# Spreads, clearings, waits and orders at the two ends of a two-layer attention kernel

## The edit

- V's bias is spread over its tile by ScalarE ahead of its other work, not by VectorE, and the third buffer of the values is cleared by GpSimd, not by VectorE.
- V's bias of layer 1 is projected once at the start and put into the residual of the batches that VectorE turns; before, a matmul added it to each of the last two. The order of the weights in memory follows.
- GpSimd adds the summed bias to group 0's rows one step later, and so on for each group.
- Batch 30's values no longer wait for batch 29 to be normalised; they stand behind unit 1's turn, and the output projection of group 14's first half stands ahead of that turn. Behind batch 31 the turns and the residual change places with batch 30's turn.
- Unit 3 of batch 20 is turned into another bank, ahead of batch 19's values.
- Group 14's output is scaled by ScalarE and stored ahead of the last two batches, not by VectorE and behind them.

Declarations, the new numbering of the weights and the host's list of them are left out:

```diff
@@ -153,7 +154,7 @@
                 return D_ps[1] if late(n) or n == 0 else S_ps[0]
-            return D_ps[1] if r == 3 and late(n) else E_ps
+            return D_ps[1] if r == 3 and late(n + 1) else E_ps
@@ -201,7 +202,7 @@
             load_w(W_V, 1, s_w_v)
-            load_w(W_G, 2, s_w_go)
+            load_w(W_G, 3, s_w_go)
             load_mask(1)
@@ -222,13 +223,12 @@
                     store(G - 5)
-            for G in range(NG - 5, NG - 2):
+            for G in range(NG - 5, LAST_G):
                 store(G)
...
                 sp.dma_start(out[:, at:at + 128], y_out[:, LAST_G % 2, half(b)]).then_inc(s_out[LAST_G % 2], 16)
-            store(NG - 2)
             for par in range(2):
@@ -263,7 +263,7 @@
                     pe.wait_ge(s_vaug, G + 1)
-                if by_dve(n - 1):
+                if 0 < n <= NB:
                     pe.wait_ge(s_on, n)
@@ -287,16 +287,16 @@
                     pe.wait_ge(s_exp, UN * n - 1 if late(n - 1) else UN * n)
+                if r == 3 and n == LATE - 1:
+                    pe.wait_ge(s_y, NORM_IN_D0 - NG0)
                 if r == 1 and n == 0:
                     pe.wait_ge(s_tT, 2)
-                elif r == 1 and n == LATE:
-                    pe.wait_ge(s_y, NORM_IN_D0 - NG0)
                 elif r == 1 and late(n):
...
                 if r == 3:
-                    pe.wait_ge(s_exp, UN * n + (2 if late(n) else 3))
+                    pe.wait_ge(s_exp, UN * n + (2 if late(n + 1) else 3))
                 for i in range(UH):
@@ -470,11 +470,8 @@
-            def with_bias(out, g, b):
-
-                pe.wait_ge(s_bv, 2)
+            def residual(out, g, b):
                 mm(out, ident[:], x3b_all[:, g, half(b)], start=True, stop=False)
-                mm(out, bv_wide[:, 1], W(W_O1), start=False, stop=False)
@@ -483,8 +480,10 @@
                 pe.wait_ge(s_w_go, 16)
-                pe.wait_ge(s_bv, 1)
-                mm(O_ps[:, half(2)], bv_wide[:, 0], W(W_O), start=True, stop=True).then_inc(s_bo, 1)
+                pe.wait_ge(s_bv, 2)
+                for k, w_o in enumerate((W_O, W_O1)):
+                    last = mm(O_ps[:, half(2 + k)], bv_wide[:, k], W(w_o), start=True, stop=True)
+                last.then_inc(s_bo, 1)
@@ -566,17 +565,15 @@
                     o_back(n - 3)
                 turn(n - 1, 2)
-                if n > LATE:
-                    turn(n - 1, 3)
+                turn(n - 1, 3)
                 if n == LAST:
                     turn_xn2(m - 4)
                 values(n - 2)
-                if n == LATE:
-                    turn(n - 1, 3)
                 if n == LAST:
                     turn(n, 0)
+                    attn_out(NG - 2)
+                    turn(n, 1)
                     values(n - 1)
-                    turn(n, 1)
                     return
                 if odd:
@@ -600,18 +597,17 @@
             turn(LAST, 2)
+            of_29 = sum_at(NG - 2)[:, half(1)]
+            residual(of_29, LAST_G - 1 - NG0, 1)
+            turn(LAST, 3)
             o_turn(LAST - 1)
-            attn_out(NG - 2)
-            of_29 = sum_at(NG - 2)[:, half(1)]
-            with_bias(of_29, LAST_G - 1 - NG0, 1)
-            turn(LAST, 3)
             attn_out_turned(LAST - 2, of_29, s_OP)
             values(LAST, (0,))
...
             attn_out_30()
             pe.wait_ge(s_exp, UN * N)
-            with_bias(last_sum(1), LAST_G - NG0, 1)
+            residual(last_sum(1), LAST_G - NG0, 1)
             turn_xn2(NG - 4)
             turn_xn2(NG - 3)
@@ -717,10 +713,8 @@
                 if any_group(G):
-                    if G < RV - 1:
+                    if G < RV:
                         act.wait_ge(s_ones, 2 * G + 2)
-                    elif G == RV - 1:
-                        act.wait_ge(s_ones2, 2)
                     else:
@@ -736,6 +730,8 @@
             def start():
+                for k, n in enumerate((BV, BV1)):
+                    A(bv_wide[:, k], ident[:], ACT.Identity, bias=col(n), scale=0.0).then_inc(s_bv, 1)
                 xn_out(0)
@@ -786,8 +782,8 @@
                     xn2_out(m - 4)
                     exps(n, 0)
+                    exps(n, 1)
                     o_out(n - 1)
-                    exps(n, 1)
                     return
                 o_out(n - 2)
@@ -814,6 +810,7 @@
             xn2_out(NG - 3)
             norm_b(NG - 2)
+            xn2_out(NG - 2)
             y_last(0)
             y_last(1)
@@ -950,13 +947,6 @@
-            def y_whole():
-                G = NG - 2
-                dve.wait_ge(s_R2, G + 1)
-                dve.wait_ge(s_y, G - NG0)
-                dve.wait_ge(s_out[G % 2], 16 * ((G - NG0) // 2))
-                V.tensor_scalar(y_out[:, G % 2], norm_at(G), col(GAM), col(BET), ALU.mult, ALU.add).then_inc(s_y, 1)
-
             def sum_x3(g):
@@ -981,6 +971,9 @@
                 dve.wait_ge(s_rows, 16)
                 dve.wait_ge(s_bo, 1)
+
+                V.tensor_copy(bias_o1[:, 0], rep[:, R_BO1])
+                V.tensor_tensor(bias_o1[:, 1], O_ps[:, half(3)], rep[:, R_BO1], ALU.add)
                 V.tensor_tensor(bias_og[:], O_ps[:, half(2)], rep[:, R_BO], ALU.add).then_inc(s_bsum, 1)
                 dve.wait_ge(s_bsum, 1)
@@ -998,12 +991,6 @@
                 stats_of_x(1)
-                V.memset(v_aug[:, RV - 1], 0.0).then_inc(s_ones2, 1)
-                dve.wait_ge(s_ones2, 1)
-                V.memset(v_aug[:, RV - 1, :, :, :, HD], 1.0).then_inc(s_ones2, 1)
-                dve.wait_ge(s_ident, 2)
-                for k, n in enumerate((BV, BV1)):
-                    V.tensor_scalar(bv_wide[:, k], ident[:], 0.0, col(n), ALU.mult, ALU.add).then_inc(s_bv, 1)
                 k_first_out(0, D_ps[1][:, half(0)])
@@ -1087,7 +1074,6 @@
             norm_last(1)
-            y_whole()
@@ -1131,6 +1117,8 @@
                 pool.wait_ge(s_xn, g + 1)
+                if g == 0:
+                    pool.wait_ge(s_bsum, 2)
                 xs = x_all[:, 2 * g:2 * g + 2]
@@ -1142,7 +1130,8 @@
                 pool.wait_ge(s_x3, g + 1)
-                G_.tensor_tensor(grouped(x3b_all[:, g]), grouped(x3[:, g % 2]), per_row(rep[:, R_BO1]), ALU.add).then_inc(s_x3b, 1)
+                G_.tensor_tensor(grouped(x3b_all[:, g]), grouped(x3[:, g % 2]), bias_o1[:] if by_dve(NB + 2 * g + 1) else per_row(rep[:, R_BO1]), ALU.add
+                                 ).then_inc(s_x3b, 1)
@@ -1157,7 +1146,7 @@
                 mask_bias(0)
-                for ring in range(RV - 1):
+                for ring in range(RV):
                     G_.memset(v_aug[:, ring], 0.0).then_inc(s_ones, 1)
@@ -1174,8 +1163,8 @@
                 subtract(n, 3)
-                if first_layer(m) and m > 0:
-                    biased_x(m)
+                if first_layer(m - 1):
+                    biased_x(m - 1)
@@ -1191,9 +1180,6 @@
                 subtract(n, 3)
-                if n == 1:
-                    pool.wait_ge(s_bsum, 2)
-                    biased_x(0)
```

More of the change, by code:

```diff
@@ L32 @@
 R_BO, R_BG, R_B2, R_BO1, NREP = 0, 1, 2, 3, 4
-W_K, W_Q, W_V, W_G, W_O, W_1, W_2, W_Q1, W_K1, W_V1, W_O1, W_O1T, NW = 0, 1, 2, 3, 4, 5, 9, 13, 14, 15, 16, 17, 18
+W_K, W_Q, W_V, W_G, W_O, W_O1, W_1, W_2, W_Q1, W_K1, W_V1, W_O1T, NW = 0, 1, 2, 3, 4, 5, 6, 10, 14, 15, 16, 17, 18
 def build(nc, x, ctxT, mask, w, vecs, rows, out):
@@ L47, in build @@
         s_vecs, s_rows, s_vec_ready = sem("vectors_loaded"), sem("rows_loaded"), sem("vectors_scaled")
-        s_ident, s_zero, s_ones, s_ones2 = sem("ident_made"), sem("kbd_zeroed"), sem("v_aug_set"), sem("v_aug_2_set")
+        s_ident, s_zero, s_ones = sem("ident_made"), sem("kbd_zeroed"), sem("v_aug_set")
         s_S, s_max, s_sub = sem("scores_ready"), sem("max_ready"), sem("max_subtracted")
@@ L83, in build @@
         bias_og = sb("bias_og", [128, 128])
+        bias_o1 = sb("bias_o1", [128, 2, 128])
         expo = sb("expo", [128, 2])
@@ L1239, in _laid_out @@
     turned = lambda a: a.reshape(2, 4, 2, 8, -1).transpose(1, 0, 2, 3, 4).reshape(128, -1)
-    side = [by_head(Wk.T), by_head(Wq.T), Wv.T, Wg.T, turned(Wo.T), W1.T, W2.T.reshape(4, 128, 128).transpose(1, 0, 2).reshape(128, 512),
-            by_head(Wqkv[:128].T), by_head(Wqkv[128:256].T), Wqkv[256:].T, Wo1.T, turned(Wo1.T)]
+    side = [by_head(Wk.T), by_head(Wq.T), Wv.T, Wg.T, turned(Wo.T), Wo1.T, W1.T, W2.T.reshape(4, 128, 128).transpose(1, 0, 2).reshape(128, 512),
+            by_head(Wqkv[:128].T), by_head(Wqkv[128:256].T), Wqkv[256:].T, turned(Wo1.T)]
     bk0 = by_head(bk)[0]
```

## The computation

```python
# layer 0 (x, context, mask: 16 batches of 128x128, float32)
t = layer_norm(x, g1, be1)
x = x + attn(t, t, mask, Wq, bq, Wk, bk, Wv, bv) @ Wo.T + bo
x = x + (context @ Wg.T + bg)
t = layer_norm(x, g2, be2)
x = x + relu(t @ W1.T + b1) @ W2.T + b2
# layer 1: queries from x, keys and values from the context, no mask
o = attn(x, context, None, Wq1, bq1, Wk1, bk1, Wv1, bv1)   # softmax(q k / sqrt(8)) v
out = layer_norm(o @ Wo1.T + bo1 + x, gamma, beta)
```

## The kernel as it stood

| what | before |
|---|---|
| time, median of 3 runs | 231.41 us (231.2 to 231.5) |
| time of the profiled execution | 231.37 us |
| its span | 229.5 us |
| TensorE matmuls busy | 215.3 us (94%) |
| GpSimd busy | 178.1 us (78%) |
| VectorE busy | 176.4 us (77%) |
| ScalarE busy | 143.7 us (63%) |
| granted TensorE clock | 0.994 |

### Profiler output for the unedited kernel

The page is one execution under the profiler, slowest core; times in us unless marked ns, Lnnn a source line. Parts: engine busy times, 40 slices in busy tenths (PEclk is TensorE's granted clock), DMA queues, the critical chain, the costliest instruction groups (busy, mean ns, idle before and its releaser), DMA issues.

```text
span 229.5 us, 7365 instructions
## 1 busy us (share of the span) xinstructions
PE 215.3 (94%) x2370; PEld 165.4 (72%) x2370; DVE 176.4 (77%) x1301; ACT 143.7 (63%) x314; POOL 178.1 (78%) x229
## 2 busy tenths in 40 slices
PE   6797988999999999999999999999999999999781
PEld 6575666777798777977779777786677777777560
DVE  3897888978788786985859855676678887888672
ACT  2565558576685767755666557766666586866441
POOL 3689989897979979797795966777877878789911
PEclk9999999999999999999999999999999999999997
DMA  6207172000000000000000000000000101000002
GB/s 190 75 19 220 40 220 106 16 1 26 0 3 24 3 23 4 4 23 1 26 0 3 24 3 16 11 3 27 3 24 9 40 16 34 20 31 3 23 5 90
DMA packets 7814, 8.09 MB, mean 35 GB/s; under 512 B 1632, under 2 KB 7136, under 8 KB 7776
## 3 DMA queue, kind: packets, MB, share of 16 engines
q1 hardware_dynamic: 7488, 7.35, 10.0%
q10 hardware_dynamic: 288, 0.27, 0.4%
HBM read 4.60 MB, written 1.05 MB: 25 GB/s over the span
## 4 chain that ended last, share of the span: by engine, by line
PE 79%; POOL 7%; DVE 5%; issue 2%; DMA 2%; SPq 1%; ACT 1%; POOLq 0%; ACTq 0%
PE E L301 15%; PE S L256 13%; PE O L280 11%; PE D L430 6%; POOL t_sb L1105 5%; PE D L301 4%; PE S L301 4%; PE D L413 3%; PE D L422 3%; PE D L373 3%; PE D L374 2%; PE D L400 2%; PE O L464 1%; PE O L463 1%; DVE t_sb L836 1%
## 5 line engine op out<-in xcount | busy, mean ns | idle before, releaser
L1105 POOL TENSOR_TENSOR t_sb<-t_sb,mx 128x512 f32<-128x512 f32 x128 | 130.3, 1040 | 29.6 <-DVE t_sb L836 16.9
L636 ACT ACTIVATE p_sb<-E 128x512 f32<-128x512 f32 x85 | 50.7, 597 | 47.9 <-PE E L301 46.9
L836 DVE TENSOR_SCALAR_CACHE_REDUCE t_sb<-S 128x128 f32<-128x128 f32 x256 | 55.8, 286 | 17.5 <-PE S L256 17.5
L834 DVE CUSTOM_DVE_ANT_0 t_sb<-S,mb 128x128 f32<-128x128 f32 x256 | 56.4, 284 | 8.7 <-PE S L256 8.6
L301 PE MATMUL E<-ident,t_sb 128*128 128x128 f32 x340 | 53.0, 278 | 3.0 <-ACT p_sb L636 3.0
L301 PEld LDWEIGHTS E<-ident,t_sb 128*128 128x128 f32 x340 | 37.6, 141 | 23.7 <-POOL t_sb L1105 16.5
L256 PE MATMUL S<-kbd,q_sb 32*128 32x512 f32 x256 | 36.5, 639 | 0.6 <-ACT kbd L694 0.5
L280 PE MATMUL O<-p_sb,v_aug 128*32 128x128 f32 x960 | 32.4, 276 | 0.0
L280 PEld LDWEIGHTS O<-p_sb,v_aug 128*32 128x32 f32 x960 | 24.4, 109 | 6.1 <-issue 5.8
L834 DVE DVE_READ_ACCUMULATOR2_ANT mx<- 128x1 f32 x256 | 21.3, 83 | 0.0
L836 DVE DVE_READ_ACCUMULATOR t_sb<-S 128x1 f32 x256 | 21.3, 83 | 0.0
(11 more groups left out here) (160 smaller groups left out, 354.0 us busy)
## 6 DMA issues: line engine op xcount, KB each, us to landing
kbd<-k_sb SPq DMA_DIRECT2D x60, 32.0 KB, 1.8
x_all<-in_x SPq DMA_DIRECT2D x8, 128.0 KB, 2.8
m_all<-in_mask SPq DMA_DIRECT2D x8, 128.0 KB, 3.2
cT<-in_ctxT SPq DMA_DIRECT2D x2, 512.0 KB, 5.4
out_dram<-y_out SPq DMA_DIRECT2D x7, 128.0 KB, 1.9
wT<-in_w SPq DMA_DIRECT2D x1, 512.0 KB, 6.2
wT<-in_w SPq DMA_DIRECT2D x1, 320.0 KB, 5.7
rep<-in_rows ACTq DMA_DIRECT2D x1, 256.0 KB, 4.0
```

Source lines behind the costliest of these rows:

```text
L636: A(p_sb[:, u % RP], turn_bank(n, r)[:], ACT.Exp).then_inc(s_exp, 1)
L834: last = V.tensor_tensor_reduce(t, s, mb[:, n % 2], 1.0, -3.4e38, ALU.add, ALU.max, top)
L836: last = V.tensor_scalar(t, s, 1.0, None, ALU.mult, ALU.max, accum_out=top)
L1105: G_.tensor_tensor(t, t, mx[:, u % RT].unsqueeze(2).to_broadcast([128, UH, S]), ALU.subtract).then_inc(s_sub, 1)
```

## Measured

The kernel now needs 1.2% less time.

The changed kernel took 228.26 us in the median of four runs (227.91 to 229.51), the kernel before 231.31 us beside it: a ratio of 0.9882, 95% interval 0.9841 to 0.9924. The profiled execution took 227.91 us, the least of the four; its span is 226.1 us, 3.4 us less than before. The rest of this document breaks those 3.4 us down; the medians lie 3.05 us apart.

A forecast was written before the change was run, and what follows sets the result against it. TensorE bounds the long middle (94% busy), so the gains lie at both ends: 231.4 - 0.7 (start) - 2.1 (end) = 228.6 us, rounded to 228.8; range 227.9 to 230.3.

The forecast's parts named there:

- Main cause: End: TensorE idles 1.68 us before batch 30's values until VectorE has normalised batch 29; without that wait they end near 215.8, not 216.8.
- The size at the end: End: VectorE, after batch 30's normalisation, group 13's scaling and group 14's statistics, starts batch 31 at 219.35, not 221.06: 1.7 us.
- The order at the end: End: without the wait, batch 30's values follow unit 1's turn, and the turns are no longer behind them; no separate size.
- The store: End: the last store stands second in its queue, no longer third (issued at 227.06): 0.4 us.
- The start: Scores begin 0.7 us earlier without VectorE's spreads; after give-backs about 0.2 remains, plus 0.5 from GpSimd's moved bias sum: 0.7 us.
- Batch 21: Long middle: TensorE bounds it, and the change leaves almost nothing different there; no gain counted.
- The allowance for a head start that is lost in the middle: Middle: a head start is seldom carried through whole, so 228.6 is rounded to 228.8 us.
- The other side: GpSimd's later bias sums make VectorE wait some 0.4 us in eight odd steps, 3.2 in all: 231.9 us; slower: chance 0.05.

## Afterwards

### Why the prediction was right in its total, and which of its terms were not

The forecast was 228.8 us with a range of 227.9 to 230.3; the kernel took 228.26, against 231.31 before. The main cause is the end of the kernel: 1.8 of the 3.4 us between the two traces arose there, and removing one wait of TensorE gives 1.75 of them.

- **Main cause, right.** The forecast put the largest gain at the end and took it from one idle gap: TensorE waited 1.68 us to sum batch 30's values, until batch 29 had been normalised. The two use different PSUM banks, so nothing is lost without that wait. With that one wait taken out of the kernel before, and nothing else changed, it took 229.54 us against 231.22, ratio 0.9916 (0.9899 to 0.9933), and the stretch from batch 31's scores to VectorE's work on batch 31's output fell from 11.12 to 9.37 us. The whole change brings it to 9.33.
- **The size at the end, right: 1.7 us forecast, 1.79 measured.** The forecast followed the gain past the gap and found that VectorE would limit it (batch 30's normalisation, group 13's scaling, group 14's statistics). In the changed kernel's trace these stand without a gap from 216.66 us to 218.49, where batch 31's output begins. The limit is a narrow one: the forecast had VectorE free 0.65 us after batch 31's values (219.35 against 218.7), and in the trace it began 0.24 us after they ended (218.49 against 218.25), because batch 31's values ended 0.3 us later than forecast (219.03 on the old timeline, with the 0.78 us added by which batch 31's scores came earlier). With the wait alone removed, VectorE even waited for TensorE.
- **The order at the end, credited with too much.** The forecast took the removed wait and the new order as one gain and did not price them apart. With the old order and no wait the stretch takes 9.15 us, so the new order costs 0.18 us; with the new order and the wait put back it takes 10.18, so the order helps only while the wait is there (with both as before, and V's bias added by a matmul, it was 11.12). Those matmuls, which the forecast gave no price at the end, are what fits 9.37 against 9.15 us, with the wait gone and the old order in both: one pair took 0.22 us on the chain.
- **The store, right in kind, small in size: 0.4 us forecast.** From VectorE's last scaling of batch 30 to the end of the span took 4.60 us before and 3.91 after, 0.69 less; with the store alone put behind the others again it took 4.82. One issue of 0.43 us is gone, and the transfer that now ends the kernel is 64 KB, no longer 128 KB.
- **The start, the step that failed: 0.7 us forecast, 0.32 at batch 3's scores and 0.39 from batch 5's on.** The first scores did start 0.80 us earlier, a little more than the 0.7 counted. The forecast then gave back 0.22 us for one more projection on TensorE and some 0.5 us for a copy and a sum that are new on VectorE, and said that 0.2 remains; by its own terms nothing does (0.7 - 0.22 - 0.5). The copy and the sum took 0.19 and 0.28 us as usual. What cost the time was a sum that had been there all along: its two operands in SBUF, it met GpSimd's subtraction (14.75 to 15.79 us), stood 1.02 us instead of 0.29, and nearly all of the lead was gone at batch 1's first maximum (15.87 us against 15.90). Before, that sum ran at 15.35 us, just ahead of a subtraction that began at 15.51. With that sum made early, the time from batch 0's scores to batch 3's fell from 17.49 to 16.91 us, and up to batch 2's scores the start gave back only 0.12 us (10.91 against 10.79 before), not 0.7. The step from batch 2 to batch 3 then won 0.22 us (6.22 to 6.00), where the forecast counted 0.5 for moving a bias sum of 0.68 us on GpSimd; no run moved that one back, so the cause of the 0.22 is argued, not shown.
- **Batch 21, missed: 0 forecast, 0.40 measured.** The forecast said that the change leaves almost nothing different in the middle. One of the four units of batch 20 is now turned into another bank, ahead of batch 19's values, and ScalarE reaches its copy of those values sooner. With only that undone, the step from batch 21's to batch 22's scores takes 5.53 us, not 5.35: at least 0.18 us is the order's (five kernels with the new order took 5.06 to 5.35). The other 0.22 came by the key transfer, whose four issues took 3.81 us together in the traced execution of before (one of them 1.79 us) and landed last; in two other kernels with the old order they took 3.52 and 3.53 us, did not come last, and the step was 5.53 us.
- **The allowance for a head start that is lost in the middle, 0.2 us, had no ground.** The forecast rounded from 228.6 to 228.8 for it; in the traces the lead of 0.39 us at batch 5 is still 0.39 at batch 21.
- **The other side did not come.** The forecast's way to a slower kernel was that the bias sums on GpSimd make VectorE wait in eight steps, 3.2 us in all (its 231.9 us lies between 228.6 + 3.2 and 228.8 + 3.2). They moved later by one batch for group 0 and by two for the others, and made VectorE wait nowhere that shows: the lead stays within 0.01 us of 0.39 from batch 5's scores to batch 21's.

So the total was held up in part by luck: the start gave 0.3 us too little, and batch 21 gave 0.4 us that were not counted. The stretch behind VectorE's first work on batch 31 gave 0.8 us where 0.4 was counted, so the trace gained 3.4 us and not 2.8; by the medians it is 3.05.

On the stalled sum, the Trainium skill's page "SBUF — State Buffer", section "Who interferes with whom", says that a VectorE instruction with two SBUF inputs contends with a GpSimd instruction that reads SBUF, but not with one that only writes it. The traces agree on both halves: 1.02 us beside a subtraction, 0.26 us beside a clearing. The same section says that a VectorE instruction in a two-port mode, which a `tensor_scalar` can enter, contends with GpSimd and that whichever is issued second blocks fully; this fits the second spread of V's bias in the kernel before, 1.30 us beside a clearing of 1.24 us that began just ahead of it, where the first spread took 0.25 us, though no run here separates that from other causes.

### What to carry to other kernels

When an engine idles on one semaphore late in a pipeline, check what that wait protects: here a wait written for a shared bank also held batch 30, which has a bank of its own, and dropping it was worth 1.75 us, where reordering around it (with V's bias taken out of that stretch) was worth 0.94. Before you count a gained start, look at what the earlier work will now meet on the other engines: an instruction that was short only because its neighbour had not begun yet can take the gain back. And compare the lead batch by batch; a single total hid two errors of 0.3 and 0.4 us.

### What the runs showed of the hardware that I had not expected

- A 128x128 float32 sum on VectorE with both operands in SBUF took 1.02 us beside GpSimd's subtraction (which read SBUF) and 0.26 us beside GpSimd's clearing (which only wrote). With one operand in PSUM it took 0.29 us beside the same subtraction.
- The four issues of batch 22's key transfer took 3.5 to 3.8 us together in the three kernels with unit 3 of batch 20 in its old place (in the kernel before, one issue alone took 1.79 us), and about 2.6 us in the five with the new place. The issues' own data is the same; the cause wasn't found.
- The start of the first scores moved by up to 0.4 us from execution to execution of nearly the same program (9.04 to 9.40 us in five kernels that share the changed start). TensorE's first turn took 0.44 or 0.46 us in the two earliest and 0.69 in the others, with the granted clock at 1.00 from 5 to 11 us in all of them; why is open. Like compared with like, the changed start is still ahead: 9.07 against 9.87 us behind a short first turn, 9.30 to 9.40 against 10.02 behind a long one. So a lead has to be read from steps between batches, not from absolute times.
- In the run with the store put back, the granted clock fell from 1.00 to 0.50 (1.2 GHz) between 222.0 and 222.5 us, while TensorE was idle, after it had been busy for 0.32 us of 220 to 221 and 0.44 us of 221 to 222. A turn of 128x128 then took 0.48 us, against 0.33 us at 1.00. The changed kernel was as little busy there (0.42 and 0.44 us) and kept 1.00 up to 224 us; why they differ is open.
